# Moving a weight fold out of its own stage into the first five steps of a query pipeline

## The edit

N and G of the fold are carried out inside steps 0 to 4 of the query pipeline: behind S, TensorE does N of two pairs in each of the steps 0 to 3, and G of two pairs in each of the steps 1 to 4. The scaling and the copies of VectorE stand in the same steps behind its work on that step's S, and those of ScalarE ahead of that step's logarithm and exponential. G now uses two PSUM banks instead of four, N two instead of three; of the 16 copies into `gt`, ScalarE and VectorE each make 8 (12 and 4 before). The blocks for the denominator (`dblk`) get a place of their own in `ekr` and are made before step 0, the weights of the loss in step 5 instead of 2, and GpSimd's memset in its step 6 instead of ahead of its loop.

```diff
--- before
+++ after
         def dblk(c):
-            return nring[:, c * 128:c * 128 + 128]
+            return ekr[:, 10752 + c * 128:10880 + c * 128]
...
@@ TensorE
-            t.wait_ge(y_ev, 16)
-            for s in range(C + 2):
-                if s < C:
-                    nb = pb[(0, 1, 6)[s % 3]]
...
-                if s >= 2:
-                    c = s - 2
-                    t.wait_ge(nt_ev, c + 1)
...
-                    if c >= 2:
-                        t.wait_ge(g_eva, G_EVA[c - 2])
-                        if c % 2 == 1:
-                            t.wait_ge(g_evv, G_EVV[c - 2])
-                    for half in range(2):
-                        o = pb[2 + 2 * (c % 2) + half][:, 0:512]
...
+            def fold_n(c):
+
+                nb = pb[6 + c % 2]
+                if c == 0:
+                    t.wait_ge(y_ev, 16)
+                    t.wait_ge(a_ev, 16)
+                if c >= 2:
+                    t.wait_ge(nt_ev, c - 1)
+                for kc in range(C):
+                    b = kc * 1024 + c * 128
+                    t.matmul(nb[:, 0:128], w3[:, b:b + 128], yt[:, b:b + 128],
+                             start=(kc == 0), stop=False)
+                t.matmul(nb[:, 0:128], kring[0:1, c * 128:c * 128 + 128],
+                         kring[0:1, 2048 + c * 128:2176 + c * 128],
+                         start=False, stop=True).then_inc(n_mm, 1)
+
+            def fold_g(c):
+
+                t.wait_ge(nt_ev, c + 1)
+                if c >= 1:
+                    t.wait_ge(g_eva, c)
+                    t.wait_ge(g_evv, c)
+                for half in range(2):
+                    o = pb[2 + half][:, 0:512]
+                    mm = t.matmul(o, nring[:, c * 128:c * 128 + 128],
+                                  w4[:, c * 1024 + half * 512:c * 1024 + half * 512 + 512],
+                                  start=True, stop=(c > 0))
+                    if c == 0:
+                        mm = t.matmul(o, dprow[:],
+                                      kring[0:1, 1024 + half * 512:1536 + half * 512],
+                                      start=False, stop=True)
+                    mm.then_inc(g_mm, 1)
...
@@ TensorE, step g of the pipeline, pass n = g
                     if n == 0:
                         t.wait_ge(a_ev, 16)
-                        t.wait_ge(nt_ev, 8)
+                        t.wait_ge(y_ev, 14)
...
                     mm.then_inc(s_mm, 1)
+
+                if g < 4:
+                    fold_n(2 * g)
+                if 1 <= g <= 4:
+                    fold_g(2 * g - 2)
+                if g < 4:
+                    fold_n(2 * g + 1)
+                if 1 <= g <= 4:
+                    fold_g(2 * g - 1)
                 n = g - S_WO
...
@@ ScalarE
-            for c in range(C):
-                for half in range(2 - c % 2):
-                    a.wait_ge(g_mm, 2 * c + half + 1)
-                    a.activation(gt[:, c * 1024 + half * 512:c * 1024 + half * 512 + 512],
-                                 pb[2 + 2 * (c % 2) + half][:, 0:512], AF.Identity, bias=0.0,
-                                 scale=1.0).then_inc(g_eva, 1)

             a.wait_ge(v_eps, 1)
             for g in range(NSTEP):
+                if 1 <= g <= 4:
+                    for c in (2 * g - 2, 2 * g - 1):
+                        a.wait_ge(g_mm, 2 * c + 1)
+                        a.activation(gt[:, c * 1024:c * 1024 + 512], pb[2][:, 0:512],
+                                     AF.Identity, bias=0.0, scale=1.0).then_inc(g_eva, 1)
                 n = g - S_LN
...
@@ VectorE
+            def scale_n(c):
+
+                nb = pb[6 + c % 2]
...
+                v.wait_ge(n_mm, c + 1)
+                v.tensor_scalar(nring[0:64, c * 128:c * 128 + 64], nb[0:64, 0:64],
+                                dcol[0:64, 8 + c:9 + c], None, ALU.mult)
+                v.tensor_scalar(nring[64:128, c * 128 + 64:c * 128 + 128],
+                                nb[64:128, 64:128], dcol[64:128, 8 + c:9 + c], None,
+                                ALU.mult).then_inc(nt_ev, 1)
+
+            def take_g(c):
+                v.wait_ge(g_mm, 2 * c + 2)
+                v.tensor_copy(gt[:, c * 1024 + 512:c * 1024 + 1024], pb[3][:, 0:512]
+                              ).then_inc(g_evv, 1)
+
-            v.wait_ge(g_mm, 16)
+            v.wait_ge(y_mm, 16)
             for c in range(C):
                 x = v.tensor_scalar(dblk(c), blk1_s[:], dcol[:, 16 + c:17 + c], None, ALU.mult)
             x.then_inc(dblk_ev, 1)
...
@@ VectorE, step g, behind the subtraction input (tensor_add) and the maximum of pass n = g
-                if g == 2:
+                if g < 4:
+                    scale_n(2 * g)
+                if 1 <= g <= 4:
+                    take_g(2 * g - 2)
+                if g < 4:
+                    scale_n(2 * g + 1)
+                if 1 <= g <= 4:
+                    take_g(2 * g - 1)
+                if g == 5:
                     loss_weights()
...
@@ GpSimd
-            g.wait_ge(n_mm, 8)
-            g.memset(w3[64:65, W3_H:W3_H + 2048], 1.0).then_inc(g_hone, 1)
...
                     g.tensor_mul(phi(n), phi(n), rd(n)).then_inc(phn, 1)
+                if s == 6:
+                    g.wait_ge(n_mm, 8)
+                    g.wait_ge(phn, n + 1)
+                    g.memset(w3[64:65, W3_H:W3_H + 2048], 1.0).then_inc(g_hone, 1)
+                    g.wait_ge(g_hone, 1)
```

More of the change, by code:

```diff
@@ L294, in x2t @@
             return xt[:, b:b + 128]
-        G_EVA = [2, 3, 5, 6, 8, 9, 11, 12]
-        G_EVV = [0, 1, 1, 2, 2, 3, 3, 4]
         def x2t_wait(e, lt):
@@ L410, in _ @@
             t.wait_ge(drow_ev, 1)
-            t.wait_ge(y_ev, 16)
-            for s in range(C + 2):
-                if s < C:
-                    nb = pb[(0, 1, 6)[s % 3]]
[L415 to L425, removed]
-                if s >= 2:
-                    c = s - 2
-                    t.wait_ge(nt_ev, c + 1)
-                    if c == 1:
-                        t.wait_ge(b_ev, 1)
-                    if c >= 2:
-                        t.wait_ge(g_eva, G_EVA[c - 2])
-                        if c % 2 == 1:
-                            t.wait_ge(g_evv, G_EVV[c - 2])
-                    for half in range(2):
-                        o = pb[2 + 2 * (c % 2) + half][:, 0:512]
[L437 to L444, removed]
@@ L476, in _ @@
                     if n == 0:
-                        t.wait_ge(g_eva, 12)
-                        t.wait_ge(g_evv, 4)
+                        t.wait_ge(g_eva, 8)
+                        t.wait_ge(g_evv, 8)
                     if n >= 2:
@@ L498, in _ @@
                         t.wait_ge(dblk_ev, 1)
+                        t.wait_ge(b_ev, 1)
                     t.wait_ge(d_t[n % 3], 16 * (n // 3 + 1))
@@ L729, in _ @@
                 v.tensor_copy(w1[:, i * 512:i * 512 + 512], pb[6 + i % 2][:, 0:512]).then_inc(a_ev, 1)
[L730 to L746, removed]
-            v.wait_ge(g_mm, 16)
+            def scale_n(c):
+                nb = pb[6 + c % 2]
+                if c == 0:
+                    v.wait_ge(v_nz, 1)
+                v.wait_ge(n_mm, c + 1)
[9 more added lines that the diff above has]
+            v.wait_ge(y_mm, 16)
             for c in range(C):
@@ L981, in _ @@
             g.dma_start(w2[:], wbase).then_inc(d_wbase, 16)
-            g.wait_ge(n_mm, 8)
-            g.memset(w3[64:65, W3_H:W3_H + 2048], 1.0).then_inc(g_hone, 1)
-            g.wait_ge(g_hone, 1)
             for s in range(32 + S_LN):
```

## What the kernel has to compute

```python
q, k, v = heads(x @ Wq.T + bq), heads(x @ Wk.T + bk), heads(x @ Wv.T + bv)
alpha = softmax over (tokens, features) of k @ W0 - 0.5 * sum(k * k)
N   = einsum('bhlf,bhld->bhfd', alpha, v)
D   = sum(alpha, axis=2)
phi = softmax(q @ W0, axis=-1)
out = einsum('bhlf,bhfd->bhld', phi, N) / (einsum('bhlf,bhf->bhl', phi, D) + 1e-6)
x   = layernorm(x + out @ Wo.T + bo)
idx = argmin over experts of losses(mean of x, mean of x * x)
x   = layernorm(x + x @ base_W.T + base_b + expert(idx)(x))
```

## Where the time went without the edit

| | |
|---|---|
| time, median of 3 runs | 397.52 us (396.26 to 397.89) |
| the profiled execution: time, span of its slowest core | 396.43 us, 394.5 us |
| spans of the 8 cores in it | 390.2 to 394.5 us |
| TensorE busy | 353.2 us (90%) |
| VectorE busy | 240.7 us (61%) |
| ScalarE busy | 177.9 us (45%) |
| GpSimd busy | 93.2 us (24%) |
| share of the chain that ended last: TensorE, VectorE, DMA | 64%, 14%, 7% |

### Profiler output for the unedited kernel

One profiled execution on the slowest core, in us unless ns is written; L12 is line 12 of the kernel. 1 busy time (PEld: TensorE's weight loads), 2 busy tenths in 40 slices (PEclk: granted clock), 3 DMA queues, 4 the chain that ended last, 5 costly groups with the idle time before them and its releaser, 6 DMA issues.

```text
span 394.5 us, 6475 instructions; the slowest of 8 cores (390.2 to 394.5 us)
## 1 busy us (share of the span) xinstructions
PE 353.2 (90%) x1963; PEld 171.6 (43%) x1963; DVE 240.7 (61%) x467; ACT 177.9 (45%) x325; POOL 93.2 (24%) x103
## 2 busy tenths in 40 slices
PE   0499999997999999989999999999799979599990
PEld 0045555553544545534444444444344434134440
DVE  0226777874001323686787798999978940367764
ACT  1025555552111112636676776676553002166755
POOL 8600000000000000137655655556420041000000
PEclk9999999998999999999999999999899999769996
DMA  6999999999900000942136435335222139425454
GB/s 79 157 161 171 166 158 170 181 170 168 173 14 2 1 2 0 156 86 56 40 77 85 56 79 75 63 65 83 55 40 42 27 42 147 79 113 206 163 213 162
DMA packets 43683, 39.24 MB, mean 99 GB/s; under 512 B 35713, under 2 KB 36353, under 8 KB 42754
## 3 DMA queue, kind: packets, MB, share of 16 engines
q0 software_dynamic: 6320, 21.83, 35.0%
q1 hardware_dynamic: 37330, 17.00, 17.9%
HBM read 43.88 MB, written 8.39 MB: 132 GB/s over the span
## 4 chain that ended last, share of the span: by engine, by line
PE 64%; DVE 14%; DMA 7%; issue 6%; POOL 4%; ACT 2%; DVEq 1%; POOLq 0%; ACTq 0%
PE pb L360 15%; PE pb L332 14%; PE pb L482 9%; PE pb L449 7%; PE pb L469 7%; DMA w<-wk 4%; DMA w<-convb,expidx 3%; DVE ekr L821 2%; DVE yt L786 2%; PE pb L346 2%; PE pb L348 2%; PE pb L569 2%; POOL ekr L991 1%; DVE mx L824 1%; PE pb L503 1%
## 5 line engine op out<-in xcount | busy, mean ns | idle before, releaser
L332 PE MATMUL pb<-xt,w 128*128 128x512 bf16 x256 | 64.7, 396 | 16.3 <-DMA xt<-xT 14.2
L482 PE MATMUL pb<-gt,ekr 128*128 128x512 bf16 x256 | 61.4, 383 | 2.3 <-POOL ekr L996 2.3
L449 PE MATMUL pb<-w,xt 128*128 128x512 bf16 x256 | 61.5, 390 | 1.0 <-ACT yt L664 0.7
L469 PE MATMUL pb<-w,xt 128*128 128x512 bf16 x256 | 60.0, 379 | 0.0
L360 PE MATMUL pb<-ekr,xr 128*128 128x512 bf16 x256 | 58.7, 387 | 0.9 <-ACT ekr L588 0.9
L583 ACT ACTIVATE kring<-pb,smallsb 128x512 bf16<-128x512 f32 x32 | 22.0, 687 | 51.5 <-PE pb L332 51.5
L991 POOL TENSOR_TENSOR ekr<-ekr,mx 128x512 f32<-128x512 f32 x32 | 33.3, 1041 | 48.0 <-DVE mx L824 48.0
L332 PEld LDWEIGHTS pb<-xt,w 128*128 128x128 bf16 x256 | 23.9, 100 | 43.0 <-issue 21.9
L449 PEld LDWEIGHTS pb<-w,xt 128*128 128x128 bf16 x256 | 25.3, 100 | 34.5 <-issue 7.2
L482 PEld LDWEIGHTS pb<-gt,ekr 128*128 128x128 bf16 x256 | 25.0, 98 | 32.1 <-issue 3.0
L996 POOL TENSOR_TENSOR ekr<-ekr,kring 128x512 bf16<-128x512 bf16 x32 | 37.0, 1156 | 7.6 <-ACT kring L618 7.6
(11 more groups left out here) (135 smaller groups left out, 442.6 us busy)
## 6 DMA issues: line engine op xcount, KB each, us to landing
out<-yt SPq DMA_DIRECT2D x16, 512.0 KB, 2.6
xr<-xtok POOLq DMA_DIRECT2D x4, 1024.0 KB, 54.4
xt<-xT POOLq DMA_DIRECT2D x3, 1024.0 KB, 34.2
w<-wk POOLq DMA_DIRECT2D x8, 256.0 KB, 18.4
w<-wq POOLq DMA_DIRECT2D x1, 2048.0 KB, 74.1
w<-wv POOLq DMA_DIRECT2D x1, 2048.0 KB, 86.0
w<-wo POOLq DMA_DIRECT2D x1, 2048.0 KB, 97.2
w<-wbase POOLq DMA_DIRECT2D x1, 2048.0 KB, 15.5
```

Source lines behind the costliest of these rows:

```text
L332: mm = t.matmul(pb[i % 2][:, 0:512], w1[:, c * 1024 + kc * 128:c * 1024 + kc * 128 + 128], xt[:, ltb * 4096 + kc * 512:ltb * 4096 + kc * 5 ...
L449: mm = t.matmul(bank[:, 0:512], x2t(lt, kc), w2[:, wb:wb + 512], start=(kc == 0), stop=(alone and kc == C - 1))
L469: mm = t.matmul(pb[n % 2][:, 0:512], x2t(lt, kc), w1[:, wb:wb + 512], start=(kc == 0), stop=(kc == C - 1))
L482: mm = t.matmul(pb[5 + half][:, 0:512], phi(2 * lt + c // 4)[:, (c % 4) * 128:(c % 4) * 128 + 128], gt[:, c * 1024 + half * 512:c * 1024 + ...
```

## Forecast, written ahead of the run

TensorE was taken as the bound where the change acts; 7.2 us of new waits less 2.7 us of filled gaps put the end 4.5 us later, at 401.8 us, range 398.2 to 404.0 us.

## On the chip

New time over old: 1.0223, so slower.

| | before | after |
|---|---|---|
| time, median | 397.35 us | 406.61 us (405.74 to 406.79) |
| ratio, 95% interval | | 1.0223 (1.0198 to 1.0249) |
| profiled execution: time, span of the slowest core | 396.43, 394.5 us | 406.79, 404.9 us |
| TensorE busy | 353.2 us (90%) | 356.2 us (88%) |
| VectorE, ScalarE, GpSimd busy | 240.7, 177.9, 93.2 us | 244.1, 175.5, 93.2 us |

The change costs 9.3 us.

The account below looks back on a forecast made before the run.

Parts of the forecast that it names:

- the old gaps: TensorE between fold and steady pipeline: idle 0.47 us for a copy of G, 1.61 first transposes, 0.66 a logarithm; 2.74 in all.
- seven new waits: TensorE in the new order: each new gap costs its full length, 7.2 us added in all.
- 0.4 for the first S: Start of the pipeline: the first S must wait for the last copy into `w1`, 0.4 us later than the fold began.
- 0.4, 1.0, 1.0 and 1.8 for the G: Steps 1 to 4: G waits for VectorE's copy, queued behind bias add, maximum and, in steps 1 to 3, a scaling.
- 1.5 for the first transpose: Step 3: transposes wait in SyncE's list for the late eighth N, so the denominator waits about 1.5 us.
- 1.1 for a logarithm behind a copy: Step 4: ScalarE's logarithm, needed by the second denominator, stands behind the last copy of G: 1.1 us.
- no later stage gives time back: After the fold's steps: the net 4.5 us delay is carried to the end of the kernel.
- 7.2 us added, 2.7 removed, net 4.5 us: TensorE's sum: new waits add 7.2 us, filling existing gaps removes 2.7, so the kernel ends 4.5 us later.
- The other side: Copies come early enough that the fold only fills existing gaps: up to 2.7 us earlier, about 395 us; over 0.5% faster: 0.08.

## Afterwards

### Why the prediction was right in its direction and wrong in its size

**The main cause.** Moved into the pipeline, the fold left TensorE idle in steps 1 to 4, mostly because G (the two matmuls by `Wo` of a pair of heads) had one pair of PSUM banks and each G waited for VectorE's copy of the one before, which stood behind that step's bias add, maximum and scalings: 4.38 us of waits on the slowest core. The idle stretches then brought the granted clock down from 2.4 to 1.2 GHz for parts of steps 4 and 5. With a second pair of banks for G alone the time fell from 406.61 to 400.13 us, which is 6.5 of the 9.3 us lost, waits and clock together; with the other added waits removed as well, all but that of the first step for `w1`, it was 395.17 us, with the fold in the same steps.

**What held.** The prediction said that TensorE bounds the kernel there, that the old gaps were worth only 2.74 us, and that seven new waits would cost 7.2 us: 0.4 for the first S (the eight matmuls that begin a step), 0.4, 1.0, 1.0 and 1.8 for the G, 1.5 for the first transpose, which is issued behind the eighth N (the nine matmuls by `Wv` of a pair of heads), 1.1 for a logarithm behind a copy. The trace of the slowest core shows 0.53; 0.36, 1.20, 1.27 and 1.55; 1.27; and 1.11 us, together 7.29. Each has the releaser that was named. (The 2.74 us hold for the slowest core; four other cores had a fourth gap of 1.44 to 1.82 us in the kernel before.) Single terms are off by up to 0.27 us either way; that they cancel in the sum is luck. That no later stage gives time back held too, nearly: between the last copy into `w1` and the third group of matmuls with `gt`, the folded matrix, the median core lost 9.0 us, the kernel 9.3.

**What failed.** The step "7.2 us added, 2.7 removed, net 4.5 us" left out the clock and the memset; on the slowest core the net was 10.01 us.

- It priced all work at full clock. On the slowest core S of steps 4 and 5 took 3.01 and 3.22 us in the chain of work that ended last instead of 1.73, one G 1.06 instead of 0.59 and a denominator 0.59 instead of 0.38: 3.45 us at the lower level. Net of what ran in time that TensorE waited anyway the fall is worth about 3.0 us: with the memset moved, one core kept its clock at 1.00 through the same waits and took 40.68 us between the two points named above, two comparable cores whose clock fell 43.64 and 43.59 us. With matmuls of no use placed in the waits, the granted clock was full on all cores and the kernel 2.2 us faster (404.38 us), though TensorE had more to do; so the idle time was the cause, not load. Why one core kept its clock through the same waits stays open. The prediction had the idle time in hand and did not ask what it does to the clock. The Trainium skill, "TensorE: Matmul & The Clock Gate", section "A second HAM failure mode: psum-queue depth-cycling", tells of a kernel that cycles through PSUM banks and idles briefly between its groups of matmuls so often that its clock goes back and forth between the two levels. The trace agrees: on the slowest core the granted clock is 1.00 (2.4 GHz) up to 178 us, 0.50 (1.2 GHz) from 180 to 182, 1.00 from 183 to 186 and 0.50 from 187 to 189, behind waits of 1.1 to 1.6 us each, and an S takes 3.15 us instead of 1.89.
- It took the move of GpSimd's memset from ahead of its loop into step 6 for free. There its 1.80 us delay the product for the third group with `gt`, which waits 1.31 us for it on the slowest core. With the memset moved to the last step this wait was gone on all cores; the gain in time, from a ratio of 1.0223 to 1.0159 with overlapping intervals, is not settled by itself, but between the two points named above a core with the same clock was 1.5 us faster. The first group waits another 0.41 us for GpSimd, which the sum left out as well. That wait stayed on three cores with the memset moved; the product that it waits for stands in GpSimd's list behind the subtraction of step 5, which starts at 191.63 us, when that step's maximum is taken.

So 7.29 + 1.72 + 3.45 us, less the old 2.74, make 9.72 of the 10.01 us between the two slowest cores; 0.3 us are not assigned.

**The other side.** The way to a faster kernel that was named, the fold only filling the old gaps at about 395 us, is real: it was reached at 395.17 us, but only after banks, orders, SyncE's load and the memset were changed as well.

That a G must wait for the copy out of its bank at all is no choice of the kernel. The Trainium skill, "PSUM — Partial Sum Buffer", section "PSUM bank collisions raise a hardware error", says that a matmul into a bank collides with another engine's read in the same quadrant of 32 partitions, and asks for a semaphore for each bank, or each quadrant of it. Every kernel run here keeps such waits, so no run shows a collision.

### What to carry to other kernels

Before work is moved into the gaps of a pipeline, add up the gaps: here they were 2.74 us, and each wait that the new order makes is paid in full against that. When a producer shares one pair of PSUM banks and its copies stand in a list behind other work, give it a second pair first; it was worth 6.5 us here, waits and clock together. And idle time of TensorE is to be priced twice, for itself and for the work behind it, which may run at the lower clock (about 3.0 us here), while a small instruction moved into a busy engine's loop (a memset of 1.80 us) has to be traced to the product behind it.

### What the runs showed of the hardware that was not expected

- One wait of 1.61 us ahead of the first denominator left the clock full in the kernel before, on all cores; several of 1.2 to 1.3 us with short work between them brought it down on all eight cores of the changed kernel, and on seven of the eight with the memset moved.
- With the second pair of banks all cores had the same wait of 2.6 us for the first transpose, and the S behind it took 3.19 us on one core and 1.89 us on another; the mean granted clock from 157 to 191 us was 0.95 on four cores and 1.00 on the other four. Here the same wait cost the clock on some cores and not on others.
- A memset of 2048 bf16 elements on one partition took GpSimd 1.80 us, longer than its product of 128 x 512 elements (1.15 us).
